# Graph network in two edge phases: empty slots, clears, last additions and own-term copies rearranged

**Trace summary.** One profiled execution on the slowest core, in us unless ns is written; L12 is line 12 of the kernel. 1 busy time (PEld: TensorE's weight loads), 2 busy tenths in 40 slices (PEclk: granted clock), 3 DMA queues, 4 the chain that ended last, 5 costly groups with the idle time before them and its releaser, 6 DMA issues. The chain is left out here.

```text
span 2408.2 us, 33233 instructions
## 1 busy us (share of the span) xinstructions
PE 1595.5 (66%) x9301; PEld 1164.3 (48%) x9301; DVE 1678.1 (70%) x4230; ACT 1057.3 (44%) x2994; POOL 1158.8 (48%) x1148
## 2 busy tenths in 40 slices
PE   0678556556556556289999966366667666667288
PEld 0677334334434335289999954133333333334267
DVE  8997766666777667677888737577777777777801
ACT  0374333334333334212222216577777777774331
POOL 0243566666666660124555410566666666661052
PEclk9888676766676775599999976676766777667689
DMA  3012544444444452288999972566666666663332
GB/s 104 3 5 57 157 114 114 113 115 116 114 115 114 114 103 68 73 279 279 308 307 311 302 233 79 156 176 176 175 176 176 176 176 176 176 171 38 94 89 22
DMA packets 205141, 352.13 MB, mean 146 GB/s; under 512 B 38224, under 2 KB 116364, under 8 KB 204972
## 3 DMA queue, kind: packets, MB, share of 16 engines
q0 software_dynamic: 68000, 167.73, 27.8%
q1 hardware_dynamic: 136972, 182.41, 24.4%
HBM read 318.55 MB, written 31.48 MB: 145 GB/s over the span
## 5 line engine op out<-in xcount | busy, mean ns | idle before, releaser
L1172 POOL DMA_INDIRECT e_rows<-table,e_gidx x880 | 847.5, 963 | 454.4 <-issue 230.9
L1232 DVE TENSOR_TENSOR acc<-acc,e_psO 128x260 f32 (+1 forms) x880 | 462.1, 525 | 180.3 <-DMA edge_rows<-row_out 101.6
L1439 PE MATMUL e_psO<-e_rows,e_oh 128*128 128x260 f32 x880 | 357.2, 571 | 236.4 <-DVE acc L1232 181.5
L1439 PEld LDWEIGHTS e_psO<-e_rows,e_oh 128*128 128x128 f32 x880 | 223.5, 278 | 316.9 <-issue 261.7
L2271 PE MATMUL e_psO<-e_rows,e_oh 128*128 128x456 bf16 x440 | 221.0, 502 | 117.1 <-issue 104.9
L1409 ACT ACTIVATE e_rows<-e_psA 128x16 f32<-128x16 f32 x110 | 20.3, 184 | 394.3 <-DVE e_psA L1400 258.7
L1321 PE MATMUL e_psA<-e_own_of_unit,e_ohT 128*128 128x12 bf16 (+1 forms) x880 | 77.9, 177 | 132.2 <-issue 99.7
L2176 ACT ACTIVATE away<-iota_b,etype 128x200 bf16<-128x200 bf16 x440 | 165.2, 446 | 0.0
L2272 PE MATMUL e_psO<-e_rows,e_oh 128*128 128x256 bf16 x440 | 162.6, 369 | 0.0
L2273 PE MATMUL e_psO<-e_rows,e_oh 128*128 128x256 bf16 x440 | 162.2, 369 | 0.0
L1321 PEld LDWEIGHTS e_psA<-e_own_of_unit,e_ohT 128*128 128x128 bf16 x880 | 66.8, 105 | 185.6 <-issue 144.9
(11 more groups left out here) (442 smaller groups left out, 3691.8 us busy)
## 6 DMA issues: line engine op xcount, KB each, us to landing
hot_run<-in_L_ffn_w_dram SPq DMA_DIRECT2D x107, 512.0 KB
XN<-in_L_ffn_w_dram SPq DMA_DIRECT2D x85, 512.0 KB
e_edge_row<-edge_rows SPq DMA_DIRECT2D x110, 256.0 KB
e_edge_row<-edge_rows SPq DMA_DIRECT2D x110, 128.0 KB
e_rows<-table,e_gidx POOLq DMA_INDIRECT x880
table<-frow SPq DMA_DIRECT2D x25, 192.5 KB
table<-chunk_steps SPq DMA_DIRECT2D x25, 130.0 KB, 2.1
normed_rows<-Z SPq DMA_DIRECT2D x5, 642.5 KB
```

What stands on the lines that cost most here:

```text
L1172: pool.indirect_dma_start(out=rows[:, r, t, 0:width], out_offset=None, in_=table, in_offset=bass.IndirectOffsetOnAxis(ap=gidx[:, r, t:t + ...
L1232: v.tensor_tensor(d, d, psO[:, units * (r % (4 // units)) + j, 0:accw], ALU.add).then_inc(S["added"], 1)
L1439: return pe.matmul(out[:, 0:A0], oh[:, r, t, :], rows[:, r, t, :], start=start, stop=stop)
```

**Starting point.**

- median of three runs: 2404.8 us
- profiled execution, its own time: 2410.3 us
- span of the profiled execution: 2408.2 us, mean granted clock 0.767
- TensorE, VectorE, ScalarE, GpSimd busy: 66%, 70%, 44%, 48%
- first edge phase, first to last gather: 259.9 to about 902 us
- second edge phase, first to last gather: 1521.4 to about 2182 us
- gathers, 880 in all: 847.5 us busy, 963 ns mean
- idle of GpSimd ahead of gathers: 454.4 us, 230.9 of it after no wait that the profile shows
- clears at the start of a phase: GpSimd 2.92 and 5.04 us, VectorE 2.66 and 4.62 us
- VectorE waits for a gather: 3 times in the run, 4.6 us in all
- DMA engines, 885 to 910 us: gathers 1.61 MB in 63.7% of the engines' time
- DMA engines, 500 to 560 us: gathers 5.43 MB in 34.2% of the engines' time

**Task.**

```python
# layer 0, four heads
feats = jnp.einsum('nd,hdo->hno', x, Ws) + bs[:, None, :]
score = a_s[:, src] + a_d[:, dst] + aw_e[:, None] * elem[None, :] + ab[:, None]
w = jnp.exp(-jax.nn.relu(score / 20.0))
pooled = segment_sum(w * feats[:, dst], src); row_sum = segment_sum(w, src)
out = pooled / row_sum
...
# layer 1, one head, 200 kinds of edge
score = h[src] @ w_src + h[dst] @ w_dst + rel_e @ w_rel
alpha = jnp.exp(jax.nn.leaky_relu(score))[:, None]
alpha = alpha / jnp.sum(alpha, axis=1, keepdims=True)
msg = (h[src] + rel_e) @ weight_neighbor * alpha
agg = jax.ops.segment_sum(msg, dst, num_segments=n)
```

**Change tried.** Four things. The unpacking of the sorted records adds the partition number to the row number of an empty slot (two VectorE steps). The clear of the accumulator leaves the start of the phases: in the first, VectorE keeps half and ScalarE does the other half; in the second, GpSimd clears it in the dense phase before, the second part once all tokens are mixed. In the last two groups, the additions of the group two back are all made before the step that waits for the gathered rows. The odd own terms are copied by ScalarE, the even ones by VectorE.

```diff
--- before.py
+++ after.py
@@ -837,6 +837,8 @@
             link(v.tensor_scalar(segi[:, 0:n], other, PIECE.bit_length() - 1, None, ALU.arith_shift_right))
             link(v.tensor_scalar(key, segi[:, 0:n], -1.0, None, ALU.add))
             link(v.tensor_scalar(other, other, PIECE - 1, None, ALU.bitwise_and))
+            link(v.tensor_scalar(segi[:, 0:n], key, 0.0, unumber[:, 0:1], ALU.is_lt, ALU.mult))
+            link(v.tensor_tensor(other, other, segi[:, 0:n], ALU.add))
             for f, plane in enumerate(rest):
                 dve.wait_ge(self.turned, f + 2)
                 link(v.tensor_copy(plane, banks[f + 1][:, 0:n]))
@@ -1127,8 +1129,8 @@
         seen = sb(tag + "own_of_unit", [P, terms, UNITS_L[l]], BF16, c=c)
         ownT = sb(tag + "own_turned", [NT, terms, P], BF16, c=c)
         at_tile = sb(tag + "at_tile", [NT, UNITS_L[l]], BF16, c=c)
-        own_turned, own_placed, own_spread, own_kept, tile_marked = (
-            sem(tag + n) for n in ("own_turned", "own_placed", "own_spread", "own_kept", "tile_marked"))
+        own_turned, own_placed, own_spread, own_kept, odd_kept, tile_marked = (
+            sem(tag + n) for n in ("own_turned", "own_placed", "own_spread", "own_kept", "odd_kept", "tile_marked"))
         fetched = [sem(tag + f"rows_landed{r}") for r in range(DEPTH)]
         row_landed = [sem(tag + f"edge_row_landed{r}") for r in range(DEPTH)]
         chain = sem(tag + "chain")
@@ -1139,8 +1141,6 @@
             def _(sp):
                 if post.get("sync"):
                     post["sync"](sp, S)
-                else:
-                    sp.wait_ge(S["acc_zero"], 2)
 
                 def step(s, dyn):
                     at = locate(s, dyn, 0)
@@ -1158,8 +1158,6 @@
 
             @block.gpsimd
             def _(pool):
-                nc.gpsimd.memset(acc[:, NT // 2:, :], 0.0).then_inc(S["acc_zero"], 1)
-
                 def step(s, dyn):
                     at = locate(s, dyn, 0)
                     if at is None:
@@ -1178,7 +1176,8 @@
             @block.vector
             def _(dve):
                 v = nc.vector
-                v.memset(acc[:, 0:NT // 2, :], 0.0).then_inc(S["acc_zero"], 1)
+                if not l:
+                    v.memset(acc[:, 0:NT // 2, :], 0.0).then_inc(S["acc_zero"], 1)
                 link = Chain(dve, chain).link
                 v.tensor_scalar(at_tile[:, :], unit_tile[l][0:NT, 0:UNITS_L[l]], unumber[0:NT, 0:1], None, ALU.is_equal)\
                     .then_inc(tile_marked, 1)
@@ -1187,12 +1186,12 @@
                     dve.wait_ge(own_turned, k + 1)
                     v.tensor_copy(ownT[:, k * per:(k + 1) * per, :],
                                   psO[0:NT, k, 0:per * P].rearrange("p (k n) -> p k n", n=P)).then_inc(own_placed, 1)
-                for k in range(terms):
+                for k in range(0, terms, 2):
                     dve.wait_ge(own_spread, k + 1)
-                    v.tensor_copy(seen[:, k, :], psO[:, 3 if k % 2 else k // 2 % 3, 0:UNITS_L[l]])\
-                        .then_inc(own_kept, 1)
-
-                dve.wait_ge(S["acc_zero"], 2)
+                    v.tensor_copy(seen[:, k, :], psO[:, k // 2 % 3, 0:UNITS_L[l]]).then_inc(own_kept, 1)
+
+                if not l:
+                    dve.wait_ge(S["acc_zero"], 2)
                 if post.get("bulk"):
                     post["bulk"](dve, S, link)
 
@@ -1236,11 +1235,17 @@
                     nxt, now, last = (locate(s, dyn, d) for d in (2, 0, -2))
                     if last is not None:
                         tiles = tiles_of(last)
+                    done = 0
                     for j, score in enumerate(post["score"]):
+                        if j == post["fetched_at"] and s >= GROUPS[l] - 2 and last is not None:
+                            for done in range(done, units):
+                                add(last, tiles, done)
+                            done = units
                         if now is not None:
                             score(dve, v, now, rows, psA, sc, S, fetched)
-                        if last is not None and j < units:
-                            add(last, tiles, j)
+                        if last is not None and done < units:
+                            add(last, tiles, done)
+                            done += 1
                     if now is not None:
                         for payload in post["payload"]:
                             payload(dve, v, now, rows, psA, sc, oh, S)
@@ -1274,12 +1279,28 @@
                     nc.scalar.activation(ohT[:, r % 2, :, :], off_row[:, :, :], ACT.Relu, scale=-1.0, bias=ones[:, 0:1])\
                         .then_inc(S["ohT_ready"], 1)
 
+                def odd_terms():
+
+                    for k in range(1, terms, 2):
+                        act.wait_ge(own_spread, k + 1)
+                        nc.scalar.activation(seen[:, k, :], psO[:, 3, 0:UNITS_L[l]], ACT.Copy).then_inc(odd_kept, 1)
+
+                def clear():
+
+                    rest = acc[:, NT // 2:, :].rearrange("p t w -> p (t w)")
+                    nc.scalar.activation(rest, ones[:, 0:1].to_broadcast([P, rest.shape[1]]), ACT.Copy, scale=0.0)\
+                        .then_inc(S["acc_zero"], 1)
+
                 def step(s, dyn):
                     soon, nxt, now = (locate(s, dyn, d) for d in (3, 2, 0))
                     if now is not None:
                         post["exp"](act, now, rows, psA, sc, S)
                     if soon is not None:
                         indices(soon)
+                    if s == -3 and not l:
+                        clear()
+                    if s == -3:
+                        odd_terms()
                     if nxt is not None:
                         if l:
                             turned_hots(nxt)
@@ -1298,11 +1319,14 @@
                 pe.wait_ge(tile_marked, 1)
                 pe.wait_ge(own_placed, terms // per)
                 for k in range(terms):
-                    if k >= 2:
-                        pe.wait_ge(own_kept, k - 1)
+                    if k % 2 and k >= 3:
+                        pe.wait_ge(odd_kept, k // 2)
+                    if k % 2 == 0 and k >= 6:
+                        pe.wait_ge(own_kept, k // 2 - 2)
                     pe.matmul(psO[:, 3 if k % 2 else k // 2 % 3, 0:UNITS_L[l]], ownT[:, k, :], at_tile[:, :],
                               start=True, stop=True).then_inc(own_spread, 1)
-                pe.wait_ge(own_kept, terms)
+                pe.wait_ge(own_kept, (terms + 1) // 2)
+                pe.wait_ge(odd_kept, terms // 2)
 
                 def step(s, dyn):
                     nxt, last = (locate(s, dyn, d) for d in (1, -1))
@@ -1496,7 +1520,8 @@
                 es1.totals_of_runs()
 
             edge_phase(0, c, table0, A0, A0, acc0, H,
-                       dict(sync=l0_sync, bulk=l0_bulk, counts=l0_hot, score=(l0_own, l0_edge, l0_pair, l0_clamp), exp=l0_exp,
+                       dict(sync=l0_sync, bulk=l0_bulk, counts=l0_hot, fetched_at=2,
+                            score=(l0_own, l0_edge, l0_pair, l0_clamp), exp=l0_exp,
                             payload=(l0_payload,), spread=True, product=l0_product,
                             dve_besides=((HOT_TURNS, l1_hot), (RUN_TURNS - 1, l1_runs), (W3_TURNS, l1_w3_sums)),
                             sync_besides=((1, l1_w3_load),), dve_after=l1_totals))
@@ -1974,7 +1999,7 @@
                               loops[:, :, D:2 * D])
                 turned_kept, wl_loaded = sem("turned_kept"), sem("wl_loaded")
                 token_land = [sem(f"tok_l{i}") for i in range(NCH)]
-                token_have, mixed = sem("tok_have"), sem("tok_mixed")
+                token_have, mixed, acc_clear = sem("tok_have"), sem("tok_mixed"), sem("acc_clear")
                 wloaded, wready, chain = sem("w4_loaded"), sem("w4_ready"), sem("chain4")
                 rel_p, high_ready, mid_ready = (sem("f4_" + n) for n in ("rel_product", "high", "mid"))
                 fready, fstored = sem("f4_ready"), [sem(f"f4st{r}") for r in range(CH)]
@@ -2010,6 +2035,10 @@
                         for i in range(NCH):
                             pool.wait_ge(token_land[i], 32)
                             pool.sem_inc(token_have, 1)
+                        nc.gpsimd.memset(flat[:, NT * D:], 0.0).then_inc(acc_clear, 1)
+                        pool.wait_ge(mixed, 2 * NT)
+                        nc.gpsimd.memset(flat[:, 0:NT * D], 0.0).then_inc(acc_clear, 1)
+                        pool.wait_ge(acc_clear, 2)
 
                     @block.vector
                     def _(dve):
@@ -2273,7 +2301,7 @@
                 return pe.matmul(out[:, 0:D], lhs, row[:, 2 + D:2 + 2 * D], start=False, stop=stop)
 
             edge_phase(1, c, table1, T1 // 2, A1, acc1, 1,
-                       dict(counts=l1_counts, score=(l1_own, l1_pair, l1_leak, l1_shift), exp=l1_exp,
```

(1 more changed line is left out.)

**Forecast.** GpSimd's gathers were taken to set the pace of both edge phases. +5 at the first start, -5 at the second and -3.8 in the tails summed to -4 us: 2401 us, range 2395 to 2406.

**After the run.** The edit hardly moved the run time (+0.42%).

The changed kernel takes 2414.49 us (median of 8 runs, 2412.31 to 2417.04) against 2404.24 us for the kernel before, timed beside it (8 runs). The ratio is 1.0042, interval 1.0031 to 1.0053: 10 us slower. The profiled executions hide most of this. Their spans are 2410.1 and 2408.2 us, because the profiled execution of before (2410.3 us) was itself slower than any of its timed runs.

A forecast was written before the change was run, and what follows sets the result against it.

The forecast's parts named there:

- to the phase before, off its path: Start of the second edge phase: the 5.04 us clear moves into the dense phase, with no cost counted there.
- clears on GpSimd slow VectorE's steps in the dense phase by 6 us: Dense phase: second half of the strongest case for a slower kernel, 2410 us together with blocked row numbers costing 8 us.
- sentence on the other side: Strongest slower case: row numbers cost 8 us instead of 4.5, clears slow VectorE by 6 us; 2410 us, no own chance.
- a second misfortune: Start of the first edge phase: the blocked row numbers cost 8 us instead of 4.5, in the 2410 us case.
- The pace: Both edge phases: GpSimd issues all 880 gathers back to back, so the change can move only start and tail.
- The start of the first edge phase: Gather five starts some 4.5 us later, behind ScalarE's clear and copies; with 0.9 us of unpacking, together about +5.
- The start of the second edge phase: First gather moves from 1521.35 to about 1516.4, as the 5.04 us clear goes to the phase before: -5.
- The tails: Ends of both edge phases: spread rows end VectorE's waits of 2.87 and 1.52 us for the last gathers: -2.8 and -1.
- the additions moved ahead of them take part of the room: Both tails: moved additions (1 to 2 us) use part of the ended waits' time but let TensorE start sooner.
- The added steps of the unpacking: Unpacking before the first edge phase: two added steps cost VectorE 0.9 us more, counted in the +5 there.

**Why the prediction was wrong.**

Forecast were 2401 us (2395 to 2406), 4 us under the kernel before; measured were 2414.49, 10 us over it.

**The main cause: clearing the second accumulator on GpSimd in the dense phase was taken as free, and it costs 8.4 us.** The prediction said that this clear goes "to the phase before, off its path", and gave it no cost there. GpSimd was indeed idle there. But VectorE runs a five-column tensor_scalar on the path of that phase, normally 0.17 us, and while a GpSimd memset ran it did not complete: it took 3.98 and 4.34 us, each time until 0.03 us after the memset, of 4.26 and 5.43 us, had ended: 8.0 us more than usual for the two. The phase took 96.1 us; three profiles of kernels without those clears have 87.5 to 87.9. With this part of the change alone it was 96.3 us. With each clear cut into 16 memsets the step took 0.27 and 0.43 us, the phase 88.1 us, and the ratio to before fell from 1.0042 to 1.0010, about 7.7 of the 10 us (4 to 12 by the intervals). The Trainium skill (SBUF — State Buffer, Who interferes with whom) says that VectorE in a 2-port mode and GpSimd exclude each other for a whole instruction, and names tensor_scalar among the steps that can enter such a mode; the trace agrees with that rule, though which mode the step ran in isn't shown. The same section says that a step with two SBUF inputs contends with a GpSimd instruction that reads SBUF, and not with one that only writes it; the trace agrees: a tensor_tensor with two SBUF inputs ran in its usual 0.17 us during the same memset. The prediction had "clears on GpSimd slow VectorE's steps in the dense phase by 6 us" only in its sentence on the other side, and as an addition to a second misfortune; by itself it was enough.

**The pace was right.** The prediction took GpSimd's gathers to set the pace, so that the change moves only a phase's start and tail. From the 13th gather to the last the first phase took 622.2 us before and 621.4 to 622.0 in four kernels with one part of the change each.

**The start of the first edge phase was right in its sum.** Forecast was that ScalarE's clear and its six copies hold back the row numbers of group 1, so that the fifth gather starts 4.5 us later, and that GpSimd, which sets the pace, doesn't make it up. The fifth gather started 4.6 us later. Of the two it was the copies that did it: the clear was over 3.3 us before TensorE had the first odd term ready. With this part alone the time was 4.8 us over before (ratio 1.0020, 1.0010 to 1.0029), and the phase 6.5 us longer. That the copies by two engines are hardly faster was right too: one pair of copies per 1.17 us, where it was 1.23 (7.40 us for twelve). Wrong was that GpSimd, rid of its clear, gathers 2.8 us sooner: the first gather started 2.3 us sooner, took 3.77 us for 1.44 beside VectorE's clear, and the second one started no sooner than before. With the row numbers written first the thirteenth gather came 3.8 us sooner, and the time fell by only 2 us, within its uncertainty.

**The start of the second edge phase was right:** GpSimd's gathers begin 4.5 us sooner and stay so (the thirteenth is 5.0 us sooner). The 8.4 us were paid ahead of it: with the second phase's clear moved alone the ratio was 1.0000 (0.9991 to 1.0010).

**The tails were wrong in the second phase.** Forecast were -2.8 and -1 us for ending VectorE's waits of 2.87 and 1.52 us for the last gathers; from the last gather to the end they measured -0.9 (17.5 to 16.6) and +2.1 us (19.0 to 21.1). The waits are gone, and at the first phase's end the gathers take 5.4 us of the DMA engines' time for 1.47 MB (30.2% of 18 us) instead of 15.9 us for 1.61 MB (63.7% of 25 us). The first figure decides nothing, since that tail took 16.9 to 19.4 us in the four kernels that don't move the additions. In the second phase the step "the additions moved ahead of them take part of the room" failed: the additions had not been in the way before. They had filled the gaps between VectorE's small dependent steps: in turns they took 2.9 us, one after the other 3.8. With the additions moved alone the second tail was 21.1 us, against 17.1 to 19.0 in four kernels without the move, and 20.8 to 21.1 in all four with it. About 2 us of that are the additions of two groups; a wait of some 2.5 us, which in the kernels with the move falls behind the last gather and without it ahead of it, is in it too; what shifts it isn't shown.

**The added steps of the unpacking** cost 1.1 us each time where 0.9 was forecast. Only the first time are they on the path: the first edge phase starts 1.8 us after the start of VectorE's last unpacking step with them and without. The dense phase starts 9.0 us after the last of GpSimd's gathers with them and without, and 6.1 us after VectorE's last unpacking step with them, 7.3 without.

**The sum with the sizes measured:** +4.9 at the first start (thirteenth gather), +1.1 for the first unpacking, +8.4 in the dense phase, -5.0 at the second start, -0.9 and +2.1 in the tails: +10.6 us. Timed were +10.2. That it comes so close is partly luck: the first tail varies by 2 us and more from kernel to kernel, and the middle of the first phase, which is left out, was 1.9 us longer than before in that one profile.

**What stays open.** The four parts timed alone add up to +5 us (+4.8, 0, +0.7, -0.5), the whole to +10. Each has an uncertainty of some 2.4 us, so the gap may be chance. By the stages the dense clears alone should have cost 3 to 4 us, more than the interval of their time allows (-2.2 to +2.4 us). The dense phase of the profile of before took 91.8 us and not 87.7; 2.6 us of that lie in its last part, where the granted clock was 0.70 and not 0.85 and TensorE was busy for some 3.1 us more with the same 44 matmuls. Whether the clock is the whole reason, and why it was lower, isn't shown. Read from that profile, the two traces show the change 2 us slower, and not 10.

**What to carry to other kernels.**

Before work is moved to an idle engine, look at what its neighbour runs at that moment: a long GpSimd instruction can hold a short VectorE step to its end, and if that step is on the path, the idle time was not free. If it must be there, cut it into pieces. Work given to an engine that also feeds another (here ScalarE, which writes the row numbers for the gathers) goes behind that feeding, not ahead of it. And one profile is one execution: a stage that differs by 4 us between two traces says little until other traces of the same stage show its usual length.

**What the runs showed of the hardware.**

- A GpSimd memset held a VectorE tensor_scalar of 128x5 f32 for 3.49 to 4.34 us, in all three profiles that have the long clears (six times in six); tensor_tensor, bn_stats and steps that read PSUM ran at their usual length meanwhile (0.17 us for 128x5, 0.42 us for 128x256). Two memsets at once, on GpSimd and VectorE, in the kernel before didn't hold each other: 0.85 and 0.84 us per 1000 columns (5.04 for 5928, 4.62 for 5472), the same as alone (5.43 for 6400).
- In the other direction, GpSimd's gathers took longer beside long VectorE steps. The first gather took 3.77 us beside a VectorE memset of 2.66 us, and one that began 1 us into a VectorE tensor_tensor of 3.17 us with both inputs in SBUF took 3.02 us instead of 0.95, to 0.8 us after that step's end. In each of the eight profiles one gather is as long (2.75 to 3.87 us), and it is the one that starts 0.1 to 1.3 us into this step, be it the fifth, the eighth or the tenth of the phase; one that starts within 0.03 us of this step's start, as in the kernel before, took its usual 0.95. A tensor_tensor of 1.22 us with one input in PSUM left the gathers beside it at 0.94 to 0.95 us. The long first gather is also why GpSimd's earlier start in the first phase was worth nothing: its second gather starts 4.8 us after the phase begins in both kernels (260.18 less 255.37, and 261.63 less 256.82).
- Gathers of empty slots, which all read one row, occupied the DMA engines for longer. At the first phase's end the gathers took 9.9 us of the engines' time per MB (63.7% of 25 us for 1.61 MB), and in the middle of the phase 3.8 (34.2% of 60 us for 5.43 MB). With the rows spread and nothing else changed it was 3.6 at the end (26.6% of 25 us for 1.86 MB), about a third.
